# An expert-routed kernel: f16 tiles loaded through transposing DMA, biases moved into a weight row

### What does this kernel compute?

```python
x = x + layernorm(recurrent(layernorm(x)))          # gates, scan over time, out product
h = layernorm(x)
logits = h @ router_weight.T + router_bias           # 16 experts
top_val, top_idx = top_k(logits, 4); scores = softmax(top_val)
gate_up = einsum('th,ehd->etd', h, gate_up_proj) + gate_up_proj_bias[:, None, :]   # 256 -> 512
gate, up = gate_up[..., ::2], gate_up[..., 1::2]
gate = minimum(gate, 7.0); up = clip(up, -7.0, 7.0)
out = einsum('etd,edh->eth', (up + 1) * gate * sigmoid(1.702 * gate), down_proj) + down_proj_bias
x = x + layernorm((out * scores).sum(over experts))
```

### What does the change do?

The rows are scattered as f16 pairs: ScalarE writes the high part (`row_high`), VectorE the low part (`row_low`), 512 f16 values in the bytes of 256 f32. The tile load becomes a transposing DMA from SyncE into 8 buffers, so that the tile's two TensorE transposes and its split on ScalarE and VectorE go; the 128 pairs of destination and weight come by a small DMA from ScalarE's queue, 16 buffers deep. Since the entries of a normalized row sum to zero, its last entry is set to 1 and the last weight row is subtracted from all others; the bias takes the last row's place. The last rows are broadcast to 128 partitions by eight DMAs of 512 KB out of partition 127, two in each of the steps 3 to 6, and subtracted on VectorE (`minus_last`, eight operations of 512 columns in a step). The bias matmul of a tile goes; the router's bias is treated likewise. The gate's clip on VectorE is folded into later operations, and a tile's transposes and down product lag one tile more. The scatter of a block, except in the last two, now keeps at most two DMAs outstanding. Register loads for the tile addresses come in chunks of 16. The steps of the last stage keep their work.

```diff
...
-UN = 6
+UN = 8
+MU = 16
+NB = 3
+A_LAG, D_LAG = 3, 4
...
+        x2 = yn
...
-        up = [cut(FF) for _ in range(2)]
-        sg = [cut(FF) for _ in range(2)]
...
+            def load_sub(n):
+                sp.dma_start(sub[n % 2], last_rows[:, 2 * n:2 * n + 2, :].to_broadcast([P, 2, 2 * FF])).then_inc(sub_in[n % 2], 16)
+            for n in range(2):
+                load_sub(n)
...
+                sp.wait_ge(sub_done, 4 * (n - 1))
+                load_sub(n)
+            for c in range(PARTS_GU, PARTS - LATE, 2):
...
+                u = j % UN
                 if j >= UN:
-                    sp.wait_ge(tr_mm, j + 1 - UN)
-                    sp.wait_ge(dst_ready, j + 1 - UN)
-                load_tile(j, j % UN)
+                    sp.wait_ge(gu_mm, j + 1 - UN)
+                sp.dma_start_transpose(xq[u], routed16[ds(rows_at[j], P), 0:2 * DIM]).then_inc(xq_in[u], 16)
...
-            def tile_transposes(j):
-                pe.wait_ge(xg_in[j % UN], 16 * (j // UN + 1))
-                for k in range(KT):
-                    last = nc.tensor.transpose(PS[:, j % 2, k * P:(k + 1) * P],
-                                               xg[j % UN][:, k * P:(k + 1) * P], ident)
-                last.then_inc(tr_mm, 1)
-
             def gate_up(j, e):
-                acc = PS[:, 2 + j % 2, :]
-                mm(acc, KB[:, ds(e * P + B_PICK, P)], bias_gu[:, :], start=True, stop=False)
-                pe.wait_ge(xh_ready, j + 1)
-                pe.wait_ge(xl_ready, j + 1)
+                acc = PS[:, j % 4, :]
+                pe.wait_ge(xq_in[j % UN], 16 * (j // UN + 1))
                 w = W16[:, ds(e * (2 * PART), 2 * PART)]
                 for k in range(KT):
                     hi, lo = [w[:, h * PART + k * 2 * FF:h * PART + (k + 1) * 2 * FF] for h in range(2)]
-                    mm(acc, xh[j % 2][:, k, :], hi, start=False, stop=False)
-                    mm(acc, xh[j % 2][:, k, :], lo, start=False, stop=False)
-                    last = mm(acc, xl[j % 2][:, k, :], hi, start=False, stop=(k == KT - 1))
+                    mm(acc, xq[j % UN][:, k, :], hi, start=(k == 0), stop=False)
+                    mm(acc, xq[j % UN][:, k, :], lo, start=False, stop=False)
+                    last = mm(acc, xq[j % UN][:, KT + k, :], hi, start=False, stop=(k == KT - 1))
                 last.then_inc(gu_mm, 1)
 
...
             def tile_step(j, new, old):
-                if j == 0:
-                    tile_transposes(0)
-                if j + 1 < TILES:
-                    tile_transposes(j + 1)
-                if j >= 2 and j - 2 < TILES:
-                    act_transposes(j - 2)
-                if j >= 3:
-                    down(j - 3, old)
+                if 0 <= j - A_LAG < TILES:
+                    act_transposes(j - A_LAG)
+                if j >= D_LAG:
+                    down(j - D_LAG, old)
...
-            def norm_x1(t, par):
+            def norm_x1(t):
                 act.wait_ge(r3_ready, t + 1)
-                act.wait_ge(rows_free, t + 1)
                 for j in range(BT):
-                    last = nc.scalar.activation(rows[par][:, j, 0:DIM],
-                                                X[:, ds(BT * t + j, 1), :].rearrange("p n d -> p (n d)"),
+                    last = nc.scalar.activation(x2[:, j, 0:DIM - 1],
+                                                X[:, ds(BT * t + j, 1), 0:DIM - 1].rearrange("p n d -> p (n d)"),
                                                 ACT.Identity, bias=mr3[:, j:j + 1], scale=rs[:, j:j + 1])
                 last.then_inc(x2_ready, 1)
+
+            def row_high(t, par):
+                act.wait_ge(x2_ready, t + 1)
+                act.wait_ge(rows_free, t + 1)
+                copy(rows16[par][:, :, 0:DIM], x2, scale=float(2 ** X_BITS)).then_inc(hi_ready, 1)
 
...
-            def evac_tile(j):
-                act.wait_ge(tr_mm, j + 1)
-                copy(xh[j % 2], PS[:, j % 2, 0:DIM].rearrange("p (k t) -> p k t", k=KT),
-                     scale=float(2 ** X_BITS)).then_inc(xh_ready, 1)
+            pairs_at = []
+
+            def load_meta(t):
+                if len(pairs_at) == t:
+                    pairs_at.extend(held(tab_m, (PAD0 + (SPARE - 1) * P) * (ROW // 2) + DIM // 2 + E - 1, mybir.EngineType.Activation, t,
+                                         min(HELD, TILES - t)))
+                if t >= MU:
+                    act.wait_ge(y_sent[t % UN], 16 * (t // UN - 1))
+                act.dma_start(meta[t % MU], pairs[ds(pairs_at[t], P, ROW // 2), :]).then_inc(meta_in[t % MU], 16)
+
+            act.wait_ge(tab_ready, 1)
+            act.wait_ge(pad_sent, 16 * (E + 2))
+            for b in range(2):
+                act.wait_ge(rows_sent[b], 16 * BT * TOPK * NBLK // 2)
+            load_meta(0)
 
...
-            def scatter(t, b, i):
-
-                wait(slot_ready, t + 1)
+            def scatter(t):
+
+                b = t % 2
+                per = BT * TOPK // 2
+                pool.wait_ge(slot_ready, t + 1)
+                pool.wait_ge(lo_ready, t + 1)
                 for jk in range(BT * TOPK):
+                    lane = jk % 2
+                    if (t or jk >= 2) and t < NBLK - 2:
+                        pool.wait_ge(rows_sent[lane], 16 * (per * t + jk // 2))
                     idx = slot[b][:, jk:jk + 1].bitcast(u32)
                     pool.indirect_dma_start(routed, bass.IndirectOffsetOnAxis(ap=idx, axis=0),
-                                            rows[b][:, jk // TOPK, :], None).then_inc(rows_sent[b], 16)
-                pool.wait_ge(rows_sent[b], 16 * BT * TOPK * i + 16 * BT * TOPK)
+                                            rows[b][:, jk // TOPK, :], None).then_inc(rows_sent[lane], 16)
+                for lane in range(2):
+                    pool.wait_ge(rows_sent[lane], 16 * per * (t + 1))
...
-            def tile_step(j, e, _):
-                if j >= 2 and j - 2 < TILES:
-                    u = (j - 2) % UN
-                    wait(y2_ready, j + 1)
...
-                        wait(y_sent[u], 16 * turn)
-                    wait(xg_in[u], 16 + 16 * turn)
-                    pool.tensor_copy(wraw[u], xg[u][:, ds(e + (DIM + E), 1)])
-                    pool.tensor_copy(dstf[u], xg[u][:, ds(e + DIM, 1)]).then_inc(dst_copied, 1)
-                    wait(dst_copied, j + 1)
-                    pool.tensor_scalar(wgt[u], wraw[u], y_inv, None, ALU.mult)
-
-                    pool.tensor_scalar(dst[u], dstf[u], K[:, C_DUMP + u:C_DUMP + u + 1], None,
-                                       ALU.min).then_inc(dst_ready, 1)
-
-            pool.wait_ge(scale_ready, 2)
-            pool.wait_ge(bias_done, 1)
-            tiles(tile_step, mybir.EngineType.Pool)
+            for t in range(NBLK):
+                scatter(t)
+
+            for j in range(TILES):
+                u = j % UN
+                pool.wait_ge(meta_in[j % MU], 16 * (j // MU + 1))
...
+            def minus_last(s):
+                for b in range(2):
+                    dve.wait_ge(sub_in[b], 16 * s - 32)
+                    dve.nop(nofuse=True)
+                    for n in range(2):
+                        w = W[:, ds((4 * s + (2 * b + n - 12 + AHEAD)) * PART, PART)].rearrange("p (k x) -> p k x", k=KT)
+                        v.tensor_tensor(w[:, 0, :], w[:, 0, :], sub[b][:, n, :], ALU.subtract).then_inc(sub_done, 1)
+                        v.tensor_tensor(w[0:P - 1, 1, :], w[0:P - 1, 1, :], sub[b][0:P - 1, n, :],
+                                        ALU.subtract).then_inc(sub_done, 1)
+
...
+            def row_low(t, par):
+                dve.wait_ge(hi_ready, t + 1)
+                v.scalar_tensor_tensor(rows16[par][:, :, DIM:2 * DIM], x2, float(2 ** X_BITS),
+                                       rows16[par][:, :, 0:DIM], ALU.mult, ALU.subtract).then_inc(lo_ready, 1)
+
...
                 if s0 == NBLK:
                     dve.wait_ge(xT_mm, KT * NBLK)
-                    v.memset(bias_src, 0.0).then_inc(bias_zero, 1)
                     scales(0)
                 if s0 == NBLK + 1:
                     slots(s - 3, pm)
@@ -1214,8 +1259,11 @@
                     if on(s0, 3):
                         slots(s - 3, pm)
...
-            def x_low(j):
...
             def tile_step(j):
-                b = j % 2
-                if j == 0:
-                    x_low(0)
-                    x_low(1)
+                if 0 <= j - A_LAG < TILES:
+                    a_low(j - A_LAG)
                 if j < TILES:
-                    dve.wait_ge(gu_mm, j + 1)
-                    v.tensor_scalar(gate[b], PS[:, 2 + b, 0:FF], gu_inv, LIMIT, ALU.mult, ALU.min).then_inc(gate_ready, 1)
-                    L.send(v.tensor_scalar(up[b], PS[:, 2 + b, FF:2 * FF], gu_hi, gu_lo, ALU.min, ALU.max))
-                if j + 2 < TILES:
-                    x_low(j + 2)
-                if j < TILES:
+                    b = j % NB
+                    acc = PS[:, j % 4, :]
```

(104 more changed lines are left out.)

150 lines of the change are left out of this document (74 added, 76 removed).

### What did one profiled run look like?

One profiled execution on the slowest core, in us unless ns is written; L12 is line 12 of the kernel. 1 busy time (PEld: TensorE's weight loads), 2 busy tenths in 40 slices (PEclk: granted clock), 3 DMA queues, 4 the chain that ended last, 5 costly groups with the idle time before them and its releaser, 6 DMA issues.

```text
span 835.7 us, 15299 instructions
## 1 busy us (share of the span) xinstructions
PE 676.6 (81%) x3498; PEld 425.9 (51%) x3546; DVE 669.1 (80%) x1933; ACT 420.9 (50%) x933; POOL 511.9 (61%) x884
## 2 busy tenths in 40 slices
PE   5889998999976130399999999999999999956763
PEld 2355655566555120166666666666666666523331
DVE  4736786886776879399999999999999999928885
ACT  3436676776642557155555555555555555512222
POOL 0000046655572676478888888888888888875440
PEclk9969999999885555599999999999999999965555
DMA  8930012222121545323444343434443443279712
GB/s 307 378 143 0 1 51 86 92 78 76 72 107 40 186 164 184 106 78 106 109 107 109 99 114 99 110 107 108 109 109 107 109 108 102 87 285 362 241 36 100
DMA packets 52522, 103.87 MB, mean 124 GB/s; under 512 B 8608, under 2 KB 37424, under 8 KB 50656
## 3 DMA queue, kind: packets, MB, share of 16 engines
q1 hardware_dynamic: 35168, 61.05, 24.7%
q0 software_dynamic: 13056, 37.77, 12.0%
q10 hardware_dynamic: 4224, 4.19, 1.5%
HBM read 58.53 MB, written 44.45 MB: 123 GB/s over the span
## 4 chain that ended last, share of the span: by engine, by line
POOL 42%; issue 18%; PE 18%; DVE 12%; ACT 4%; DMA 3%; POOLq 2%; SPq 1%; DVEq 1%; ACTq 0%
POOL expert_out L904 18%; POOL routed L889 8%; POOL arena L912 6%; PE PS L465 6%; POOL arena L917 5%; PE PS L496 3%; POOL arena L913 2%; DVE small L1003 2%; PE PS L654 2%; POOL arena L915 2%; PE PS L488 2%; PE PS L473 2%; PE PS L648 1%; DMA routed<-arena,small 1%; PE PS L513 1%
## 5 line engine op out<-in xcount | busy, mean ns | idle before, releaser
L889 POOL DMA_INDIRECT routed<-arena,small x128 | 141.0, 1102 | 201.2 <-DVE small L1131 159.5
L667 ACT ACTIVATE arena<-PS 128x256 f16<-128x256 f32 (+2 forms) x172 | 71.0, 419 | 241.7 <-PE PS L585 173.8
L904 POOL DMA_INDIRECT expert_out<-arena x144 | 154.5, 1073 | 42.8 <-issue 30.8
L465 PE MATMUL PS<-arena 128*128 128x512 f32 x256 | 126.0, 634 | 7.5 <-ACT arena L667 7.5
L597 PE MATMUL PS<-W,arena 128*128 x288 | 109.7, 381 | 2.7 <-issue 0.2
L598 PE MATMUL PS<-W,arena 128*128 x288 | 109.7, 381 | 0.0
L599 PE MATMUL PS<-W,arena 128*128 x288 | 109.5, 380 | 0.0
L585 PE MATMUL PS<-K,arena 128*128 128x128 f32 x288 | 55.9, 276 | 39.0 <-DMA arena<-routed 36.1
L1280 DVE TENSOR_SCALAR arena<-PS,small 128x256 f32<-128x256 f32 x144 | 69.7, 484 | 16.9 <-PE PS L599 5.5
L465 PEld LDWEIGHTS PS<-arena 128*128 128x128 f32 x256 | 49.1, 202 | 61.3 <-issue 51.0
L617 PE MATMUL PS<-W,arena 128*128 x288 | 78.6, 273 | 0.6 <-issue 0.3
(11 more groups left out here) (160 smaller groups left out, 1393.8 us busy)
## 6 DMA issues: line engine op xcount, KB each, us to landing
arena<-routed SPq DMA_DIRECT2D x144, 144.0 KB
W<-expert_out SPq DMA_DIRECT2D x32, 512.0 KB, 7.4
W<-w_gu SPq DMA_DIRECT2D x8, 1024.0 KB, 14.0
X<-x SPq DMA_DIRECT2D x8, 512.0 KB, 5.2
W<-w_dn SPq DMA_DIRECT2D x4, 1024.0 KB, 7.5
out<-X ACTq DMA_DIRECT2D x8, 512.0 KB, 2.9
routed<-K SPq DMA_DIRECT2D x17, 144.0 KB
expert_out<-arena POOLq DMA_INDIRECT x144
```

The costliest lines, as they stand in the source:

```text
L465: last = mm(PS[:, 2 + c % 2, :], WcT[:, k, c * P:(c + 1) * P], xT[:, k, :], start=(k == 0), stop=(k == KT - 1))
L667: return nc.scalar.activation(o, i, ACT.Copy, **kw)
L889: pool.indirect_dma_start(routed, bass.IndirectOffsetOnAxis(ap=idx, axis=0), rows[b][:, jk // TOPK, :], None).then_inc(rows_sent[b], 16)
L904: pool.indirect_dma_start(expert_out, bass.IndirectOffsetOnAxis(ap=dst[u], axis=0), yb[u], None).then_inc(y_sent[u], 16)
```

### What were the times without the change?

| | before |
|---|---|
| time, median of 3 (range) | 837.76 us (834.99 to 840.05) |
| profiled execution: its time, span | 837.5 us, 835.7 us |
| 0 to 290 us: recurrent layer | TensorE busy 0.91 of the stretch 60 to 200 us, VectorE 0.74 |
| 290 to 358 us: last scatters, weight split, first tile | chain: GpSimd `routed` L889, then 8.71 us of issue |
| 358 to 734 us: 144 expert tiles | 500 to 640 us: TensorE busy 137.52 of 140 us, VectorE 131.50, GpSimd 122.67, ScalarE 76.22, granted clock 1.00, DMA share 0.40 |
| 734 to 836 us: last stage | granted clock 0.58 over 750 to 836 us |
| a weight load of 1,024 KB | 14.0 us to landing |
| `routed` scatters, 128 | 1,102 ns each on GpSimd |

### Faster or slower?

Run time went up by 2.1%.

| | before | after |
|---|---|---|
| time, median of 10 (range) | 837.46 us (832.56 to 841.71) | 856.23 us (849.66 to 864.54) |
| ratio, 95% interval | | 1.0213 (1.0175 to 1.025) |
| profiled execution: its time, span | 837.5, 835.7 us | 858.56, 856.7 us |
| start of the last block's `norm_y` | 278.9 us | 331.7 us: +52.8 |
| from there to TensorE's first matmul on a tile | 68.2 us | 70.1 us: +1.9 |

The change makes the kernel about 2% slower. The longest run after, 864.54 us, counts as slow and stays out of the ratio. The tile stage does gain, but only 37 us, and the recurrent stage loses 53; the four differences add up to the 21 us between the spans.

A forecast was written before the change was run, and what follows sets the result against it. TensorE was taken to bound the tile stage, and the chain from VectorE over ScalarE's normalization to TensorE the recurrent stage. 838 - 62 (tiles) + 15 (VectorE) + 10 (scatters, broadcasts) gave near 801 us, 80% range 765 to 865.

The forecast's parts named there:

- VectorE's own time: Recurrent stage: VectorE's subtraction and low part ahead of the y statistics lie on the path and add 12 to 18 us.
- some 10 more for DMAs: Recurrent stage: scatters held to two outstanding and broadcasts out of one partition add about 10 us as a mean.
- TensorE's 2.17 us: Tile stage: a tile falls from 2.60 to about 2.17 us, and no other engine should exceed that.
- its own terms: Recurrent stage: subtraction near 5 us in four steps, about 2 inside VectorE's wait for logits; low part 1.2 in eight.
- TensorE's saving: Tile stage: dropping two transposes (0.22 us) and the bias matmul (about 0.21) saves 62 us over 144 tiles.
- The rival on the transposing load: Tile stage: a load delivers a tile only every 3.0 us, stage 432 us, kernel near 900; chance of slower 0.22.

### Why was the prediction wrong?

The forecast was 801 us, 62 us less in the tile stage against 25 more in the recurrent stage. The kernel took 856.2 us, against 837.5 before: the recurrent stage took 53 us more, and the tile stage 37 less.

**The main cause: three operations placed late in in-order queues.** Each engine works through its operations in the order in which the program gives them. With three operations put earlier in that order, and nothing else changed, the kernel took 799.6 us instead of 856.2: 57 us less, where the forecast had missed by 55. Two steps of the forecast failed by it: that the recurrent stage grows by VectorE's own time, 12 to 18 us, and some 10 more for DMAs, and that a tile takes TensorE's 2.17 us if no engine has more work. Both price an operation by its duration and put the wait for its place in the order at nothing.

**In the recurrent stage: the copy of the f16 high part.** The recurrent stage takes 331.7 instead of 278.9 us up to the last block's normalization. The rows' f16 high part is copied by ScalarE; that copy stood behind a gate chunk (the activation of one part of TensorE's gate product) that waits for TensorE, VectorE's low part waited for the copy (17.5 us in all), the statistics of y for the low part, and the next block's gate products for those: TensorE waited 33.5 us there where it had waited 6.4. With this one copy moved ahead by a gate chunk, to where ScalarE stood idle, the kernel took 837.0 us: 19 us back, as much as the change had lost on balance. The forecast had priced the low part by its 1.2 us and not asked where its input stands in the other engine's queue.

**The squares of the weights, a second of the same kind.** They do the same work as before, but the subtraction forced them to the end of ScalarE's step, ahead of the square on which the next block's norm depends. Moved ahead of the normalization they gave 10 us (846.3). The forecast did not list this move at all.

**VectorE's subtraction: hidden behind a longer wait.** The forecast put 12 to 18 us on subtraction and low part, since VectorE's time ahead of the statistics is on the path (its own terms, 3 us in each of four steps and 1.2 us in eight, make nearly 22). With the subtraction left out the kernel took 854.6 us, 1.6 less: it ran in the time in which VectorE waited for the copy anyway. The mechanism is there once the copy is early: with all moves made, VectorE works without a wait, and the statistics start 3.1 to 4.7 us after the y product in the four steps with the subtraction, where they started 0.1 us after it before. That is near 16 us in all, the size that was forecast. It is read from the trace; the subtraction was not left out of that kernel.

**The additions for scatters and broadcasts: small at most.** The forecast took 10 us for them. With the limit on the scatters dropped the kernel took 854.6 us, 1.6 less; GpSimd had been idle for 11 to 14 us before the scatters of each of the blocks two to six. Only the seventh block's scatters start late behind those of the sixth, by 3.1 us after their slots are ready, and by 2.5 in the kernel with all three moves. The broadcasts do not read partition 127, as the description of the change and the forecast had it: their source is the DRAM tensor of weights, 512 KB landed in 4.1 and 5.7 us (medians of the two buffers), and no wait of VectorE for them is in the trace. No run left them out.

**The tile stage: TensorE's saving right, the conclusion not.** The forecast took the transposes and the bias matmul off TensorE, to 2.17 us for a tile, and argued that no other engine has more work than that. The period was 2.37 us, and 37 us were gained of 62. No engine was over-full; a chain was too long. After a tile's gate product come ScalarE's tanh, three VectorE operations, and only then VectorE's low part for an older tile, for which TensorE's next down product waits, some 0.37 us each time, in 24 of the 59 tiles of 140 us. With that operation put ahead of two of the three, the kernel took 831.3 us and the tile stage 323.9 us, 63.7 less than before, near the forecast's 62. Why the wait comes in about every second tile, and not in each, stays open.

**The rival on the transposing load did not come true.** It was that such a load delivers a tile only every 3.0 us, for a kernel near 900 us (with the forecast's other terms it would be 920). TensorE waited for such a load once, at the start of the stage, and so it did with the activations' low part moved, when the stage took one load in 2.2 us; SyncE spent 1.19 us on each, against 0.34 on the plain load before, below the 2.17 us of a tile. The Trainium skill, Advanced Engine Details and Errata, section X-Bar Transpose (TRN2), says that such a DMA is as fast as a regular one. At this kernel's demand, one of 128 KB in 2.2 us, the trace shows that it keeps up; that it is as fast is not shown, for the first one landed in 2.90 us, against 2.16 of an early plain one before, and its issue is longer.

With the three moves together the kernel took 799.6 us, 4.65% less than before. So the gain that was forecast is in the change, and the order of three operations cost it and 19 us more. That the time falls next to the forecast's 801 us is in part luck: the recurrent stage is then 25 us longer, as forecast, but 10 of those 25 stood for scatters and broadcasts, of which the traces show some 3 us at the most.

What stays open: of these 25 us, some 16 are the later start of the statistics and the rest goes with TensorE's slow return after idle time, as far as the trace shows; how they divide was not tested.

### What carries over to other kernels?

When a change adds an operation that another engine waits for, price its place in the queue, and not its duration alone: list what stands ahead of it and what that waits for. Then close the loop: follow one tile or block from engine to engine back to its start, since a loop longer than the busiest engine's work sets the period even if no engine is full. And before work is called expensive, see whether it runs inside a wait: there its removal gives nothing, until the wait is gone.

### What did the hardware show?

The granted clock made the late copy dearer than its wait. In one step of the changed kernel TensorE was granted 1.00 until it idled for 6.47 us; while it then ran eight gate matmuls it was granted 0.56 (a mix of the two levels, 1.2 and 2.4 GHz), and they took 6.75 us. In the four other steps with such a wait, of 6.3 to 6.7 us, the eight took 6.1 to 6.5 us. In the kernel before it idled 1.09 us, stayed at 1.00, and took 3.67 us for the same eight. The windows view (stretch, length, busy us and instruction count of TensorE, its weight loads, VectorE, ScalarE and GpSimd, then granted clock, DMA share, GB/s), after, then before:

```profile
214.20:220.70 6.50, 0.09 (x1) 0.00 (x0) 5.73 (x23) 2.41 (x6) 3.05 (x3) 0.69 0.22 84
220.70:227.80 7.10, 6.75 (x8) 2.52 (x8) 4.51 (x14) 6.45 (x13) 5.19 (x6) 0.56 0.30 112
```

```profile
213.90:217.40 3.50, 3.49 (x8) 1.60 (x9) 3.40 (x8) 2.56 (x4) 2.89 (x2) 1.00 0.25 84
```

So a wait of about 5 us more cost about 3 us again in the work behind it. With the squares of the weights moved earlier, and the copy still late, the same slow return (6.26 us for the eight) left only 1.0 us of the 4.7 by which the square behind them had come earlier.
